# Prologue of a transformer layer: clearing moved to GpSimd, weights and first rows in two steps, other engines for index loads and late stores, four V projections among the first maxima

### What does this kernel compute?

```python
x = x + attention(layernorm(x))          # B=4, S=1024, D=256
x = x + ffn(layernorm(x))

def attention(x):
    qkv = x @ w_qkv + b_qkv
    q, k, v = split(qkv, 3)
    q, k = rmsnorm(q, q_ln_w), rmsnorm(k, k_ln_w)     # over all 256 columns
    # 16 heads of 16: scores / 4, causal mask, softmax, times v
    return out @ w_out + b_out

def ffn(x):
    gate, up = x @ lut[gate_idx].T, x @ lut[up_idx].T  # 688 x 256 indices
    return (silu(gate) * up) @ lut[down_idx].T         # 256 x 688 indices
```

### Which lines change?

- Stacks: the clearing of ks (filled with a constant) moves from VectorE to GpSimd; GpSimd clears vaug in two halves, with roots of the first rows between them.
- Weights and rows in two steps: the columns of queries and keys are cut first, those of V during the step QK 0; the variances and roots of row tiles 0 and 1 are made after the first load, those of the other six after the fourth; the first two tiles are normalized ahead of the last load's statistics.
- A one-column copy by ScalarE stands first on that engine.
- The index loads are issued by SyncE, behind its other loads, in place of ScalarE.
- The stores of the last two quarters of the parts are issued by ScalarE, each behind its T step, in place of SyncE behind the early stack loads.
- The projections V of row tiles 0 to 3 stand among the fills of group 0 (behind fills 11, 13, 15 and 17 of 18); the first batch's periods 0 and 1 have no V any more.

```diff
@@ -145,7 +145,7 @@
 
     STATS_AT_PERIOD = {1: (0, 1), 2: (2, 3)}
     FIRST_X = 4
-    EARLY_V = 2
+    EARLY_V, START_V = 2, 4
 
 
     def lut_steps(p):
@@ -167,7 +167,8 @@
             for p, job in enumerate(TAIL):
                 jobs[p].append(job + ("carried",))
         for t, p in zip(range(EARLY_V, RT), [0, 1, 3, 4, 6, 8], strict=True):
-            jobs[p].append(("V", t))
+            if carry or t >= START_V:
+                jobs[p].append(("V", t))
         for g in range(NG):
             for l, qc in CHUNK_END.items():
                 p = NPER * g + l // 2 + 2
@@ -213,9 +214,9 @@
         return first + [job for job in jobs if job[0] != "N"] + second + [job for job in jobs if job[0] == "N"]
 
 
-    EARLY_JOBS = {1: ("V", 0), 2: ("V", 1)}
-    START_TURNS = turns(sum([pair_uses(0, f) for f in FIRST], []) + [("N", 0)]
-                        + sum([pair_uses(1, f) + ([EARLY_JOBS[f]] if f in EARLY_JOBS else []) for f in EARLY], []))
+    FIRST_JOBS = {len(FIRST) - 7 + 2 * t: ("V", t) for t in range(START_V)}
+    START_TURNS = turns(sum([pair_uses(0, f) + ([FIRST_JOBS[i]] if i in FIRST_JOBS else []) for i, f in enumerate(FIRST)], [])
+                        + [("N", 0)] + sum([pair_uses(1, f) for f in EARLY], []))
     TAIL_TURNS = dict(zip(TAIL, (0, 1, 2, 0)))
     BODY_TURNS = {(carry, nxt): turns([use for p in range(NP) for use in period_uses(p, carry, nxt)] + TAIL)
                   for carry, nxt in ((False, True), (True, True), (True, False))}
@@ -255,6 +256,7 @@
         var = sb("var", [P, RT])
         rstd = sb("rstd", [P, RT])
         minus_half = sb("minus_half", [P, RT])
+        warm = sb("warm", [P, 1])
         ss = sb("ss", [P, 2, 2])
         sse = sb("sse", [P, 2, 2])
         rs = sb("rs", [P, 2, 2])
@@ -337,7 +339,7 @@
         x_first = [sem(f"x_first{i}") for i in range(RT // 2)]
         bias_in, consts_in, x_in = sem("bias_in"), sem("consts_in"), sem("x_in")
         weights_in, wout_in = sem("weights_in"), sem("wout_in")
-        w_hi, w_cut = sem("w_hi"), sem("w_cut")
+        w_hi, w_cut, ones_made, late_stored = sem("w_hi"), sem("w_cut"), sem("ones_made"), sem("late_stored")
         later_made, tables_made, qkraw_free = sem("later_made"), sem("tables_made"), sem("qkraw_free")
         high_ready = sem("high_ready")
         bias_cut_ready, bias_placed, made = sem("bias_cut_ready"), sem("bias_placed"), sem("made")
@@ -444,6 +446,11 @@
                 sp.dma_start(bias[i:i + 1, :], bias_cut[i:i + 1, i, :]).then_inc(bias_placed, 16)
             sp.dma_start(wout_stage, w_out.rearrange("(k p) n -> p k n", p=P)).then_inc(wout_in, 16)
             sp.dma_start(lut_sb[:, :], lut.partition_broadcast(P)).then_inc(consts_in, 16)
+            full = (OC - 1) * P
+            for i, src in enumerate((gate_idx, up_idx)):
+                sp.dma_start(idx_gu[:, i, 0:OC - 1, :], src[0:full, :].rearrange("(c p) d -> p c d", p=P)).then_inc(idx_in, 16)
+                sp.dma_start(idx_gu[0:LAST, i, OC - 1, :], src[full:, :]).then_inc(idx_in, 16)
+            sp.dma_start(idx_down[:, :, :], down_idx.rearrange("(h p) n -> p h n", p=P)).then_inc(idx_in, 16)
 
             def parts_out(quarters, all_in=0):
 
@@ -479,7 +486,8 @@
             sp.wait_ge(steps_made, 1)
             for to, part in stack_pieces(0, early):
                 sp.dma_start(to, part).then_inc(stack_early, 16)
-            parts_out((2, 3), 2)
+            sp.wait_ge(parts_ready, n(parts_ready, 2))
+            sp.wait_ge(late_stored, 2 * 16)
             for to, part in stack_pieces(0, late, (0,)):
                 sp.dma_start(to, part).then_inc(stack_ready[0], 16)
             for g in range(1, NG - 1):
@@ -565,10 +573,11 @@
             nc.gpsimd.memset(minus_half[:, :], -0.5)
             pool.drain().then_inc(made, 1)
 
-            def roots_of_rows(m):
+            def roots_of_rows(m, first=0):
 
                 pool.wait_ge(var_ready, n(var_ready))
-                nc.gpsimd.tensor_tensor(rstd[:, 0:m], var[:, 0:m], minus_half[:, 0:m], ALU.pow).then_inc(rstd_ready, 1)
+                nc.gpsimd.tensor_tensor(rstd[:, first:m], var[:, first:m], minus_half[:, first:m],
+                                        ALU.pow).then_inc(rstd_ready, 1)
 
             def roots_of_qk(t):
 
@@ -579,10 +588,13 @@
                                         ALU.pow).then_inc(rs_ready, 1)
 
             pool.sem_inc(pool_self, -3)
-            nc.gpsimd.memset(vaug[:, :, :, :].rearrange("p t h c -> p (t h c)"), 0.0).then_inc(pool_self, 1)
+            nc.gpsimd.memset(vaug[:, 0:RT // 2, :, :].rearrange("p t h c -> p (t h c)"), 0.0)
+            roots_of_rows(2)
+            nc.gpsimd.memset(vaug[:, RT // 2:, :, :].rearrange("p t h c -> p (t h c)"), 0.0).then_inc(pool_self, 1)
+            roots_of_rows(RT, 2)
+            nc.gpsimd.memset(ks_all[:, :, :, :].rearrange("p g h s -> p (g h s)").bitcast(F32), STEP_PAIR).then_inc(steps_made, 1)
             pool.wait_ge(pool_self, n(pool_self))
             nc.gpsimd.memset(vaug[:, :, :, HD:HD + 1], 1.0).then_inc(vaug_made, 1)
-            roots_of_rows(RT)
 
             def cast_indices(t):
 
@@ -669,28 +681,32 @@
             banks = Banks()
 
 
-            full = (OC - 1) * P
-            act.wait_ge(x_first[RT // 2 - 1], 16)
-            for i, src in enumerate((gate_idx, up_idx)):
-                act.dma_start(idx_gu[:, i, 0:OC - 1, :], src[0:full, :].rearrange("(c p) d -> p c d", p=P)).then_inc(idx_in, 16)
-                act.dma_start(idx_gu[0:LAST, i, OC - 1, :], src[full:, :]).then_inc(idx_in, 16)
-            act.dma_start(idx_down[:, :, :], down_idx.rearrange("(h p) n -> p h n", p=P)).then_inc(idx_in, 16)
+            act.wait_ge(ones_made, 1)
+            nc.scalar.copy(warm[:, :], ones[:, 0:1])
             act.wait_ge(weights_in, 16)
-            nc.scalar.copy(wqh[:, :, :], w_stage).then_inc(w_hi, 1)
+            nc.scalar.copy(wqh[:, :, 0:2 * D], w_stage[:, :, 0:2 * D]).then_inc(w_hi, 1)
             act.wait_ge(made, 1)
             for kind, t in STEPS:
                 if kind == "X":
                     x_part(t)
                 elif kind == "QK":
+                    if t == 0:
+                        nc.scalar.copy(wqh[:, :, 2 * D:], w_stage[:, :, 2 * D:]).then_inc(w_hi, 1)
                     if t >= 2:
                         act.wait_ge(qkraw_free, t - 1)
                     qk_part(t)
                 elif kind == "T":
                     t_part(t)
+                    if t >= RT - 2:
+                        i = t - 4
+                        act.wait_ge(parts_ready, i + 1)
+                        cols = slice(i * S // 4, (i + 1) * S // 4)
+                        act.dma_start(parts_dram[:, :, :, cols].rearrange("i a p s -> p i a s"),
+                                      parts[:, :, :, cols]).then_inc(late_stored, 16)
             act.wait_ge(wout_in, 16)
             nc.scalar.copy(woh[:, :, :], wout_stage).then_inc(w_hi, 1)
 
-            act.wait_ge(parts_stored, 4 * 16)
+            act.wait_ge(late_stored, 2 * 16)
             act.wait_ge(steps_made, 1)
             for to, part in stack_pieces(0, slice(S // 2, S), (1,)):
                 act.dma_start(to, part).then_inc(stack_ready[0], 16)
@@ -704,7 +720,7 @@
                 last.then_inc(idx_bank_free, 1)
             act.wait_ge(vaug_made, 1)
             banks.turns = START_TURNS
-            for t in range(EARLY_V):
+            for t in range(START_V):
                 v_part(t)
             act.wait_ge(scale_ready, 1)
             act.wait_ge(lut_scaled, 1)
@@ -804,17 +820,18 @@
             banks = Banks()
 
 
-            nc.vector.memset(ones[:, :], 1.0)
+            nc.vector.memset(ones[:, :], 1.0).then_inc(ones_made, 1)
             nc.vector.memset(bias[:, :], 0.0)
             nc.vector.memset(key_rows[:, :, :], 0.0)
             nc.vector.memset(later_b[:, :, :], MASKED)
-            def rows_var(m, lift=1.0):
+            def rows_var(m, lift=1.0, first=0):
 
                 own()
-                for t in range(m):
+                for t in range(first, m):
                     nc.vector.bn_aggr(mv[:, t, :], stats[:, t, :])
                 own()
-                nc.vector.tensor_scalar(var[:, 0:m], mv[:, 0:m, 1], 1e-5, 1.0 / (lift * lift), ALU.add, ALU.mult).then_inc(var_ready, 1)
+                nc.vector.tensor_scalar(var[:, first:m], mv[:, first:m, 1], 1e-5, 1.0 / (lift * lift), ALU.add,
+                                        ALU.mult).then_inc(var_ready, 1)
 
             def normed(to, row, t):
 
@@ -828,8 +845,10 @@
                     dve.wait_ge(x_in, n(x_in, 16))
                 for t in (2 * i, 2 * i + 1):
                     nc.vector.bn_stats(stats[:, t, :], xin[:, t, :])
+                if first and i == 0:
+                    rows_var(2)
                 if i == RT // 2 - 1:
-                    rows_var(RT)
+                    rows_var(RT, first=2 if first else 0)
 
             def norm_tile(t):
                 if t == 0:
@@ -909,14 +928,15 @@
```

(25 more changed lines are left out.)

### Where does the old version spend its time?

One profiled execution on the slowest core, in us unless ns is written; L12 is line 12 of the kernel. 1 busy time (PEld: TensorE's weight loads), 2 busy tenths in 40 slices (PEclk: granted clock), 3 DMA queues, 4 the chain that ended last, 5 costly groups with the idle time before them and its releaser, 6 DMA issues.

```text
span 863.9 us, 19894 instructions
## 1 busy us (share of the span) xinstructions
PE 736.8 (85%) x7366; PEld 421.6 (49%) x7366; DVE 732.0 (85%) x2198; ACT 526.1 (61%) x1054; POOL 244.0 (28%) x246
## 2 busy tenths in 40 slices
PE   3755888888989888898988889988798999999998
PEld 2522444434655443465544345543354666556665
DVE  7778989999988999998899999889943778777775
ACT  2621687887668788866888877788894122121211
POOL 5510354545435454533545443000000000000000
PEclk9955899999999999999999999999999999999999
DMA  6253001023230102323010232300011101111100
GB/s 208 57 140 98 2 3 50 27 62 87 76 99 2 50 27 63 88 71 103 3 50 26 63 87 66 108 3 3 3 50 50 49 18 44 37 50 49 50 25 24
DMA packets 52667, 46.94 MB, mean 54 GB/s; under 512 B 6774, under 2 KB 46297, under 8 KB 52572
## 3 DMA queue, kind: packets, MB, share of 16 engines
q1 hardware_dynamic: 50572, 43.37, 17.8%
q10 hardware_dynamic: 2000, 2.31, 0.9%
HBM read 28.61 MB, written 16.78 MB: 53 GB/s over the span
## 4 chain that ended last, share of the span: by engine, by line
DVE 43%; PE 34%; ACT 12%; DMA 4%; issue 3%; SPq 1%; ACTq 1%; DVEq 0%; POOL 0%; POOLq 0%
DVE maxj L877 12%; DVE mfull L881 10%; ACT probs L762 8%; PE sc L1338 7%; PE ov L1424 5%; PE mx L1203 4%; PE mx L1483 4%; DVE picked L1121 4%; PE sc L1255 3%; PE mx L1228 3%; DMA xin<-in_L_attn_x_dram 2%; PE mx L1338 2%; DVE xnT L1026 2%; DVE hhi L1026 2%; PE sc L1250 1%
## 5 line engine op out<-in xcount | busy, mean ns | idle before, releaser
L762 ACT ACTIVATE probs<-sc,escale 128x512 f32<-128x512 f32 (+1 forms) x640 | 378.9, 649 | 69.1 <-PE sc L1255 58.7
L626 POOL TENSOR_TENSOR wlook<-wlook,picked 128x484 f32<-128x484 f32 x144 | 177.9, 1242 | 246.4 <-DVE picked L1121 245.9
L877 DVE CUSTOM_DVE_ANT_0 maxj<-mx,causal 128x128 bf16<-128x128 f32 (+3 forms) x512 | 219.2, 485 | 9.9 <-PE mx L1228 8.1
L881 DVE TENSOR_REDUCE mfull<-mx 128x1 f32<-128x512 f32 x256 | 162.3, 682 | 19.8 <-PE mx L1228 19.4
L1424 PE MATMUL ov<-probs,vaug 128*32 128x256 f32 (+1 forms) x2560 | 163.1, 369 | 0.0
L1228 PE MATMUL mx<-ks,qs 48*128 48x512 f16 (+3 forms) x768 | 117.2, 342 | 47.4 <-DVE mdiag L877 18.7
L1255 PE MATMUL sc<-qs,ks 50*128 50x256 f16 (+1 forms) x1280 | 118.7, 264 | 29.2 <-ACT probs L762 28.5
L1424 PEld LDWEIGHTS ov<-probs,vaug 128*32 128x32 f32 x2560 | 65.8, 110 | 67.6 <-issue 41.1
L571 POOL TENSOR_TENSOR rstd<-var,minus_half 128x4 f32<-128x4 f32 (+1 forms) x12 | 15.4, 1284 | 292.3 <-DVE var L817 292.3
L716 ACT ACTIVATE probs<-sc,gate_scale 128x512 f32<-128x512 f32 x40 | 27.5, 687 | 111.9 <-PE sc L1338 81.3
L1255 PEld LDWEIGHTS sc<-qs,ks 50*128 50x128 f16 x1280 | 47.4, 95 | 86.8 <-ACT probs L762 69.4
(11 more groups left out here) (156 smaller groups left out, 1221.5 us busy)
## 6 DMA issues: line engine op xcount, KB each, us to landing
parts_scratch<-parts SPq DMA_DIRECT2D x16, 512.0 KB, 3.2
qs<-parts_scratch SPq DMA_DIRECT2D x90, 64.0 KB, 2.3
ks<-parts_scratch SPq DMA_DIRECT2D x90, 64.0 KB, 2.2
xres<-in_L_attn_x_dram SPq DMA_DIRECT2D x32, 128.0 KB, 2.2
x_scratch<-x2t SPq DMA_DIRECT2D x32, 128.0 KB, 1.7
xin<-x_scratch SPq DMA_DIRECT2D x8, 512.0 KB, 4.1
out_dram<-x2t SPq DMA_DIRECT2D x32, 128.0 KB, 1.8
xin<-in_L_attn_x_dram SPq DMA_DIRECT2D x3, 1024.0 KB, 7.0
```

Of the source, the lines that this page charges most:

```text
L626: nc.gpsimd.tensor_tensor(w, w, picked[:, step % 2, 0:LW], ALU.add).then_inc(picked_free, 1)
L762: nc.scalar.activation(probs[:, u % NPROBS, par * HP:(par + 1) * HP, 0:w], sc_bank(u, par)[:, :, 0:w], ACT.Exp, scale=escale[:, 0:1]).then ...
L877: last = nc.vector.tensor_tensor_reduce(out=maxj[:, k, col:col + w], in0=src, in1=causal[:, BANK - w:], scale=1.0, scalar=LEAST, op0=ALU.a ...
L881: last = nc.vector.reduce_max(mfull[:, at], src, AX_X)
```

### How long did it take before?

| | |
|---|---|
| median of 3 runs | 862.86 us (861.91 to 865.53) |
| profiled execution, own time | 865.67 us |
| profiled execution, span | 863.9 us |
| PE busy | 736.8 us (85%) |
| DVE busy | 732.0 us (85%) |
| ACT busy | 526.1 us (61%) |
| POOL busy | 244.0 us (28%) |
| chain that ended last | DVE 43%, PE 34%, ACT 12%, DMA 4%, issue 3% |

### What was predicted before the run?

The prediction took a serial chain in the first 90 us, from loads through projections, store and reload to the first batch, as the bound. Savings of 3.0 + 2.2 + 3.5 = 8.7 us gave 854.2 us, range 850.5 to 859.0.

### What happened to the run time?

About level: a run takes 0.39% less time than it did.

The changed kernel takes 861.79 us (median of 20 runs, 859.09 to 865.81); the kernel before, beside it, 865.03 us (20 runs, 861.85 to 867.06). The ratio is 0.9961, with a 95% interval of 0.9950 to 0.9972: about 3.4 us faster, where 8.7 us were forecast. The profiled execution after is the lowest of its 20 runs; from 245 to 250 us its granted clock was 1.00, where the profiled execution before shows 0.66. Its span (857.3 us against 863.9 us) therefore overstates the gain, and what follows compares points early in the two traces.

A forecast was written before the change was run, and what follows sets the result against it.

The forecast's parts named there:

- its first sentence: First 90 us only: a serial chain sets the end, so a microsecond saved there should reach the end.
- the three terms of the sum: First 90 us: start 3.0 us, stores 2.2 us and V projections 3.5 us, together 8.7 us saved.
- the start: Start of chain: table load and a third of VectorE's cut off the path, ks clearing to GpSimd; 3.0 us saved.
- the stores: Two late quarter stores: ScalarE issues each as soon as made, so the last lands about 2.2 us earlier.
- the move of the V projections: Four projections fit TensorE's idle time from 63 to 76 us; about 3.8 us less 0.3 for bank waits: 3.5 us.
- The strongest way to the other side: V projections hold maxima up 1.3 us each, GpSimd's clearing takes back the start's gain; ends at 864 us; slower: 0.03.

### Why the gain was 3.4 us and not 8.7

The forecast was right in its direction, and the changed kernel fits its first sentence, that a microsecond saved in the first 90 us reaches the end: the first scores come 2.8 us earlier (81.30 to 78.47 us), the first batch's next transfer of maxima 3.0 us earlier (119.33 to 116.33), and the whole kernel 3.4 us (interval 2.4 to 4.3). It does not hold to the microsecond in every kernel: with the V projections ahead of all the matmuls for the maxima that transfer was issued 0.4 us later than before, and the kernel was still 2.1 us faster (0.9 to 3.3). What failed are the three terms of the sum, all of them too large. Adding the parts one after the other, in one profiled execution each, gives what they were worth at the first scores: the start 1.64 us, then the stores 1.60 us, then the move of the V projections -0.41 us, together 2.83 us. The -0.41 us is no cost of the V: the first matmul for the maxima began 0.68 us later in that execution (49.06 against 48.38 us), 14 us ahead of the first V, and from the first full-row maximum to the scores it took 23.56 us instead of 23.83.

**The V projections (3.5 us forecast, about nothing measured): the main cause.** With these four projections put back where they were, and everything else changed, the kernel took 0.9961 of the time before (interval 0.9947 to 0.9975), the same as the whole change. The forecast put them into TensorE's idle time among the maxima of the first group (6.15 us of 13.00 busy), counted three of them, 1.28 us each, as taken off the path behind, and took 0.3 us off for waits. That step failed twice.

First, idle time in a sum is not idle time in the order of work. The matmuls that make the rows for the maxima (the fills) and the V share a ring of four banks and one instruction order. At half clock (granted 0.50) a V takes 0.37 us of bias and 1.28 us of main matmuls, the next V needs the bank that VectorE is about to read, and the fill behind it waits for both. VectorE shows it as three idle pieces in the timeline of the changed kernel, 0.48, 0.58 and 0.40 us:

```profile
65.44 2.48 DVE L900 TENSOR_REDUCE mfull<-mx 128x1 f32<-128x512 f32 x4 [0.48 <-PE mx L1253]
...
68.50 1.29 DVE L900 TENSOR_REDUCE mfull<-mx 128x1 f32<-128x512 f32 x2 [0.58 <-PE mx L1253]
...
71.57 0.69 DVE L896 CUSTOM_DVE_ANT_0 maxj<-mx,causal 128x512 bf16<-128x512 f32 x1 [0.40 <-PE mx L1253]
```

From the first full-row maximum to the end of the maxima took 19.41 us with the V among them, and 17.66 us with the V put back: 1.75 us, where 0.3 us had been taken off. The three waits are 1.46 us of it.

Second, the V that left the stretch behind the maxima had been lying beside something else. The first scores also wait for the maxima to be transferred into qs, issued at 75.70 us and landed at 78.42. With the V gone, 4.15 us remain from the end of the maxima to the scores instead of 6.17: 2.02 us came back, not the 2.6 us of two sets of main matmuls. The third, which left the first batch and was forecast at 1.28 us, brought nothing that shows: from the first scores to the next transfer of maxima it took 37.86 us with the V moved and 38.05 us with the V put back, 38.60 to 38.88 us in the four other kernels in which the V had left this stretch, and 38.03 to 38.45 us in the three in which they had not. The chain of before ran through that V, but the stretch is not shorter without it. Why stays open between two causes: other work beside it may set the length, or TensorE's clock, which from 76 to 90 us was granted at 0.50 in every kernel in which the V had left, and at 0.64 before, 0.54 with the start alone changed and 0.76 with the V put back. No run separates the two.

**The start (3.0 us forecast, 1.2 to 1.6 us measured in the traces).** With only the start changed, the first projection of queries and keys began at 14.78 us instead of 15.80, the second store to DRAM was issued at 35.25 instead of 36.60, and the first scores came 1.64 us earlier; by the ratio it was 2.2 us (0.9 to 3.4). All of this is uncertain by some 0.6 us, as in another execution with the old start the first projection began at 15.17 us. The forecast added up what left ScalarE's and VectorE's path: a table load of 1.28 us, a third of the low part of the weights (0.6 us), and 1.1 us for a clearing of 3.47 us. The first two, 1.9 us, brought 1.0 us at the first projection. The third, with the rest of the cut now behind the first projection, brought 0.3 us more up to the second store: from the first projection to that store it took 20.80 us before and 20.47 us with the start changed. The high part of the weights was indeed ready 3.0 us earlier (10.40 instead of 13.43 us), but the chain had gone over to VectorE, which reached the low part only at 13.05 us. In a kernel with the same start where the high part was ready only at 11.56 us, the first projection still began at 14.79. One reason is GpSimd's clearing: beside the second half of the clearing of vaug VectorE normalized two tiles in 1.81 us, and in 0.72 us when that half was moved behind the clearing of ks, which brought the first projection forward to 13.70 us. That gain was lost again on the way: the third tile then waited behind both clearings, and the second store was issued at 35.10 us, within the 35.01 to 35.40 us of the kernels with the same start. The term that was mis-sized is thus the sum of savings on one engine, taken without asking which engine would be last then. The Trainium skill, in "SBUF — State Buffer", section "SBUF: two separate sides", describes a pair of ports that VectorE and GpSimd share as a lock held for a whole instruction. The trace agrees: the third tile's normalization ended at 17.56 us, 0.4 us behind the clearing that ran to 17.15, and with two clearings in a row at 17.95 us, 0.15 us behind the second, which ran to 17.80.

**The stores (2.2 us forecast; 0.0 and 1.35 us at the full-row maxima in two pairs of kernels).** The loads of the late half of the stacks, which wait for the stores, are issued at 48.88 us instead of 51.60; 0.7 us of that are due to the stores, as with them put back on SyncE it was 49.58, and 2.0 us (48.20 instead of 50.24) in the pair of kernels in which the V stayed in their old place. But with the stores on ScalarE's queue, the last load of the early half, issued by 44.15 us, took 4.87 us to land, and the first fill starts at 49.06 us; with the stores put back on SyncE, behind those loads, it started at 46.80 us. VectorE's first maxima come later, and what used to be its idle time ahead of the late stack (3.44 us) is filled with them: the full-row maxima start at 54.91 us, and at 54.87 us with the stores put back. In the pair with the V in their old place the stores brought the full-row maxima from 55.58 to 54.23 us. The V cannot be the reason for the difference, as the first of them comes at 63.2 us, behind that point; the two pairs are one comparison made twice, and the first fill alone differs by 0.7 us between like kernels. The step that failed counted the landing of the stores and not the loads that share the DMA engines with them. From issue to landing the last early load took 1.8 us before, 3.2 and 3.6 us in two kernels with the new start and the stores behind it on SyncE's queue, and 3.9 to 4.9 us in five with the stores on ScalarE's queue. In the Trainium skill, "DMA: Bandwidth & Descriptors", section "Queues, rings and completion order", each DMA engine takes turns between the queue rows that have work for it. The trace agrees in that the loads landed last where the stores came on another queue; why the last one was also slower than before ahead of stores on its own queue is not shown.

The strongest way to the other side had been named in the forecast: V holding up the maxima at low clock, and GpSimd's clearing taking back the gain at the start. Both waits happened, but smaller: three V held the maxima up by 0.4 to 0.6 us each where 1.3 us had been named, and that GpSimd's clearing cost anything by the second store is not shown. So the kernel still became faster. How much each part is worth in the final time is not settled to better than about 1.5 us, by the intervals of the ratios.

### What carries over to other kernels?

Idle time of an engine in a busy table is free only for work that takes no bank, port or place in the order from the engine that sets the pace; price the filled-in work by what the paced engine waits for it, at the clock granted in that stretch. Work removed from a chain gains only down to the next thing that lies beside it: look for the transfer or the other engine that ends next. Before work goes to an idle engine or an idle queue, look at what runs on the sharing engine at that moment.

### What did the runs show of the hardware that was not expected?

- A float32 normalization of 128 x 256 by VectorE, 0.41 us by itself, ended only behind the clearing that GpSimd was at: 1.65 us beside one clearing of 3.51 us, 3.12 us beside two. The subtraction that makes wql, which began 0.6 us ahead of the clearing of 3.51 us, was not held up: 1.16 us for 1,024 columns partly beside it, 1.76 us for 1,536 columns before.
- With two stores of 512 KB on ScalarE's queue, the last 32 KB stack load of SyncE's queue took 3.9 to 4.9 us to land in five kernels; with the stores behind it on its own queue 3.2 and 3.6 us, and before 1.8 us.
- TensorE's granted clock was at 0.50 (1.2 GHz of 2.4) from 51 to 76 us both before and after, although TensorE went from 6.15 to 11.01 us of work in the last 13 us of it; ahead of that it had worked 6.50 us (before) and 4.26 us (after) of the 15 us from 36 to 51. From 76 to 90 us it was still at 0.50 after, but at 0.76 with the V put back.
